# A graph convolution on one core: the last group of edges as one quad, its neighbours placed and added ahead of it, and products of layer 0 ahead of sums

## The chip, the cores and the metric

The kernel runs on one core of a Trainium2 chip. The metric is the device time of one execution in microseconds (us). The core has five engines, each with an instruction stream of its own that runs in order: TensorE (PE; its loads of stationary operands are listed apart as PEld), VectorE (DVE), ScalarE (ACT), GpSimd (POOL) and SyncE (SP, which here only issues transfers). Engines wait for one another on semaphores.

## The reference

```python
def conv(x, W, b, src, dst, norm, n):
    xw = x @ W
    msg = xw[src] * norm[:, None]
    return segment_sum(msg, dst, num_segments=n) + b
...
deg = segment_sum(ones, dst);  dinv = rsqrt(max(deg, 1));  norm = dinv[src] * dinv[dst]
h = conv(x, W1, b1, ...);  h = conv(h, W2, b2, ...);  h = conv(h, W3, b3, ...)
return layernorm(x + h)
```

There are 6250 nodes with 512 numbers each, and 106,250 edges, sorted by destination: 100,000 drawn ones and one loop for each node. Everything is float32.

## The kernel before, in words

Nodes are held in `acc` as 49 tiles of 128 rows; the last tile, number 48 (`TILES - 1`), is short. The kernel multiplies the three weight matrices together beforehand, so that layer 0 needs one matrix product for each tile and layers 1 and 2 need none. A layer is a sum over edges, and it is done in two ways side by side.

**Dense units.** The first tiles (8 in layer 0, 19 in layers 1 and 2) get their sums from counts of edges between tiles, which were stored as bytes in `a_dram`. A unit is one destination tile times a block of source tiles: SP loads the bytes, ACT widens them (L1593), PE multiplies (L1353), DVE adds the result to `acc` (L2199).

**Gathered groups.** All other edges are cut into chunks of 128 edges. A group is 12 consecutive chunks, and a quad is four chunks of one group, each three apart (chunks a, a+3, a+6, a+9 for a = 0, 1, 2). For each chunk POOL gathers 128 rows from `y_dram` into a ring of five quads (L1017); it may run five quads ahead of the sums. PE sums a quad by four products with 32-column one-hot matrices (`sum_quad`, L1240). The k-th chunk of a quad stands at columns 32k to 32k+31 of the array, and three quads add up to the group's sums in one bank. Then the group goes through a chain over three engines: ACT copies the sums out (`copy_slots`, L1542), DVE forms the low part (`split_slots`, L1969), PE places both parts on a node tile with two products (`place_group`, L1251 and L1252), DVE adds the result to two tiles of `acc` (`add_group`, L1987). The group's place is issued after the first sum of the next group.

The last group, number 64, has four chunks only. Before the change they make three quads: one of two chunks and two of one. So layer 0 has 168 quads, layers 1 and 2 have 123 each. Group 63 is made of the quads 162 to 164 in layer 0 and 117 to 119 in layers 1 and 2.

**Finishing a tile.** In layer 0, when all sums of a tile are in, PE turns it (`turn_done_tile`, L1266), ACT copies the turned tile (`keep_turned`, L1499), PE multiplies it by the weights (`multiply_tile`, L1282; for the last tile L1400 and L1404), DVE adds the bias (`bias_rows`, L1996), ACT scales (`scale_rows`, L1503) and SP stores it to `y_dram`. Turn and product use one bank. In layer 1 there is only bias, scale and store. In layer 2 DVE and ACT normalize the tile (`begin_norm` and `finish_norm` on DVE, L2055 to L2067, with a square root on ACT in between, L1524), and SP stores it to `out`.

The order of all this is written out by hand: for every quad q each engine has a list of what it does. Layer 0 also builds the byte counts in windows (PE L1310, DVE L2148 and L2149, ACT L1554). `UNIT0_QUAD`, `UNIT_QUAD`, `window_quad` and `FINISH` say at which quad a unit, a window or a tile is done; they are spread over the number of quads in the layer. A layer's last tile is finished in `last_tile`. The next layer's gathers wait until all 49 tiles are stored, and its first loads wait for the last product of layer 0.

Of the kernel before, what the change touches and what calls it, by code (L numbers as in the profile page):

```python
# [14 lines left out]
P = 128  # L15
EPS = 1e-5
LAYERS = 3
CPQ = 4
# [42 lines left out]
def gcn_three_layers_resnorm(nc, x, src, dst, W1, b1, W2, b2, W3, b3, out):  # L61
# [133 lines left out]
    SPLIT0_QUAD = [UNITS0_FROM - 2 if b < 2 else LOAD0_QUAD[b] + 1 for b in range(PAIRS0)]  # L195

    def units0_at(q):
        return [u for u in range(UNITS0) if UNIT0_QUAD[u] == q]
# [13 lines left out]
    def finish_quads(layer):  # L212

        if layer > 0:
            sparse = [(first_quad(layer, LAST_GROUP[t] + 1), 0, t) for t in range(DENSE, LOOP_TILES)]
            return sorted(sparse + [(UNIT_QUAD[layer][UNITS - DENSE + t] + 1, 1, t) for t in range(DENSE)])
        ready = sorted([(first_quad(0, LAST_GROUP[t] + 1) + 2, 0, t) for t in range(EARLY_DENSE, LOOP_TILES)]
                       + [(UNIT0_QUAD[UNITS0 - EARLY_DENSE + t] + 3, 1, t) for t in range(EARLY_DENSE)])
# [75 lines left out]
    FAR = SHARE + PAIR_REACH - LINE  # L294
    LAST_ROWS = len(quad_chunks(GROUPS - 1, 0)) * WIDE

# [9 lines left out]
    assert all(r * TILE_FACTOR >> TILE_SHIFT == r // PARTS_PER_TILE for r in range(WIN_PARTS)) and P * WIN_BLOCKS * TILE_FACTOR < 1 << 24  # L306
    assert all(sorted(t for q, late, t in finish) == list(range(LOOP_TILES)) for finish in FINISH)
    assert all(LAST_GROUP[t] + 1 < GROUPS for t in range(LOOP_TILES)) and window_quad(WINDOWS - 1) < LAYER_QUADS[0] - 1
    assert all(q < LAYER_QUADS[layer] for layer in range(LAYERS) for q, late, t in FINISH[layer])
# [10 lines left out]
    with ExitStack() as ctx:  # L320
# [423 lines left out]
        def _(sp):  # L744
# [343 lines left out]
        def _(pe):  # L1088
# [139 lines left out]
            def sum_quad(n):  # L1228
                r, (g, a) = n % RING_QUADS, QUAD[n]
                layer = layer_of(g)  # L1230
                opens, closes = a == 0, n + 1 == QUADS_TO[g]
# [5 lines left out]
                for k in range(len(chunks_of(n))):  # L1237
# [17 lines left out]
            def turn_done_tile(t):  # L1255
                turn = TURN_OF[0][t]
                if t < EARLY_DENSE:
# [100 lines left out]
            def dense_layer(layer):  # L1358
                for u in units_at(layer, -1):
                    dense_unit(layer, u)  # L1360
                for q in range(DENSE_QUADS):
                    g, a = QUAD[QUAD_AT[layer] + q]
                    sum_quad(QUAD_AT[layer] + q)
                    if a == 0 and q > 0:
                        place_group(g - 1)
                    for u in units_at(layer, q):
                        dense_unit(layer, u)

            def first_layer():
                for q in range(LAYER_QUADS[0]):  # L1370
                    g, a = QUAD[q]
                    windows, units = windows_at(q), units0_at(q)
                    sum_quad(q)
                    for w in windows[:1]:
# [15 lines left out]
                    for u in units[1:]:  # L1390
                        dense0_unit(u)

            def last_tile(layer):
# [9 lines left out]
                for k in range(FB):  # L1403
                    mm = pe.matmul(ps[:, LAST_PRODUCT_BANK, :], last_turned[:, k * P:(k + 1) * P], w123[:, k, :],  # L1404
                                   start=(k == 0), stop=(k == FB - 1))
                mm.then_inc(tile_multiplied, 1)

# [48 lines left out]
        def _(act):  # L1456
# [138 lines left out]
            def dense_layer(layer):  # L1595
# [7 lines left out]
                for q in range(DENSE_QUADS):  # L1603
# [5 lines left out]
                    if layer == LAYERS - 1:  # L1609
                        for t in finished_at(layer, q - 1)[-1:]:  # L1610
                            root_turn(TURN_OF[layer][t])
                    if QUAD_AT[layer] + q + 1 == QUADS_TO[g]:
# [5 lines left out]
                    if layer < LAYERS - 1:  # L1618
                        for t in finished_at(layer, q):
# [25 lines left out]
            def last_tile(layer):  # L1645
                if layer == 0:
                    act.wait_ge(dense0_done, UNITS0)
                    act.wait_ge(tile_turned, TILES)
                    act.activation(last_turned, ps[:, LAST_TURN_BANK, :], ACT.Copy).then_inc(turn_copied, 1)
                if layer < LAYERS - 1:  # L1650
                    scale_rows(layer, TILES - 1, last_h)
# [32 lines left out]
        def _(dve):  # L1684
# [265 lines left out]
            def stage_places(n):  # L1950
                c = chunks_of(n)[0]
                dve.tensor_tensor(wide_hot[:, n % RING_QUADS, :, :], iota_ps[:, 0:WIDE].unsqueeze(1).broadcast_to([P, CPQ, WIDE]),  # L1952
                                  lo_f[:, c:c + CPW * (CPQ - 1) + 1:CPW].unsqueeze(2).broadcast_to([P, CPQ, WIDE]),
                                  ALU.is_equal).then_inc(hot_ready, 1)
# [247 lines left out]
            def dense_layer(layer):  # L2202
# [7 lines left out]
                for q in range(DENSE_QUADS):  # L2210
# [25 lines left out]
                    for tile in splits_at(layer, q):  # L2236
                        low_part(layer, tile)
                    if n + 1 == QUADS_TO[g]:
                        split_slots(g)
# [7 lines left out]
            def first_layer():  # L2247
                for q in range(LAYER_QUADS[0]):
                    g, a = QUAD[q]
                    for u in units0_at(q - 1)[-2:]:  # L2250
                        add0_unit(u, g - (1 if a == 0 else 0))
                    finish_quad(q)
                    for w in windows_at(q)[HOT_AHEAD:]:
                        stage_window(w)
                    if a == 0 and q > 0:
                        add_group(g - 1)
                    for t in finished_at(0, q):
                        bias_rows(0, t, h_sb, TURN_BANK, TURN_OF[0][t])
                    for u in units0_at(q)[:-2]:
# [7 lines left out]
            def last_tile(layer):  # L2267
                add_group(GROUP_AT[layer + 1] - 1, units_before(layer, BLOCKS) if layer > 0 else 0)
                dve.wait_ge(added, 2 * GROUP_AT[layer + 1])
                if layer < LAYERS - 1:  # L2270
                    bias_rows(layer, TILES - 1, last_h, LAST_PRODUCT_BANK)
# [93 lines left out]
```

## Time and profile before

| | |
|---|---|
| time, median of three runs | 2680.35 us (2677.61 to 2681.23) |
| time of the profiled execution | 2673.63 us |
| its span, from the first to the last instruction | 2671.8 us |
| mean granted clock of TensorE in it | 0.900 |

The span leaves out 1.83 us around the first and the last instruction. In rows of a timeline the first number is the start in us from the span's start, the second the length in us, then engine, line, operation, out<-in and the count of merged instructions; in brackets stands how long the engine had been idle and what ended that. A row by windows has the stretch and its length, then busy time and count of instructions of PE, PEld, DVE, ACT and POOL, then PEclk (the granted clock as a part of 2.4 GHz), the busy share of the DMA engines and what they moved in GB/s.

### The profile page before, as it was taken

To read this page: it belongs to the slowest core of one execution; us is meant where nothing else is said; L and a number is where in the kernel's file an instruction comes from. 1 tells how busy PE (TensorE), PEld (TensorE's weight loads), DVE (VectorE), ACT (ScalarE), POOL (GpSimd) and SP (SyncE) were. 2 spreads that over 40 slices of the span, in tenths; PEclk is the share of its full clock that TensorE was granted. 3 is DMA by queue.
4 is the path that set the end of the run, shared out by engine and by line. 5 is a ranking of instruction groups with operands and counts; after the bars stand their busy time and mean duration, and the time that the engine had idled before them with its cause. 6 is when DMAs were issued, how large, how long until landed. Compare 5 with 4: busy or idle time off the path is not lost. (4 is left out here: it accounts for less than half of the span.)

```text
span 2671.8 us, 32947 instructions
## 1 busy us (share of the span) xinstructions
PE 2127.6 (80%) x10202; PEld 1184.5 (44%) x10202; DVE 1468.4 (55%) x3679; ACT 791.0 (30%) x1502; POOL 1598.7 (60%) x1680
## 2 busy tenths in 40 slices
PE   6735677888888876767988989898679999889886
PEld 6301223444444432224555555555345555555543
DVE  8425665666656653334444444445646656666667
ACT  0403443333333332222323222233322222222221
POOL 0376666666566666625666666666456666666663
PEclk7857888999999898878999999999989999999998
DMA  7755766777677776646776777777767777778875
GB/s 247 253 165 176 230 216 208 207 216 209 186 224 234 226 217 214 206 123 177 215 213 206 215 225 229 229 239 230 221 193 232 235 234 229 248 244 260 249 231 187
DMA packets 286714, 580.98 MB, mean 217 GB/s; under 512 B 72915, under 2 KB 132240, under 8 KB 286544
## 3 DMA queue, kind: packets, MB, share of 16 engines
q0 software_dynamic: 131344, 429.32, 53.5%
q1 hardware_dynamic: 155200, 149.59, 17.1%
q8 instruction: 83, 1.36, 0.2%
q14 instruction: 87, 0.71, 0.1%
HBM read 511.68 MB, written 67.06 MB: 217 GB/s over the span
## 5 line engine op out<-in xcount | busy, mean ns | idle before, releaser
L1017 POOL DMA_INDIRECT ring<-y_dram,kept x1632 | 1569.7, 962 | 942.9 <-issue 437.4
L2199 DVE SCALAR_TENSOR_TENSOR acc<-ps,acc 128x512 f32<-128x512 f32 x494 | 340.7, 690 | 495.8 <-PE ps L1353 257.0
L1240 PE MATMUL ps<-ring,onehot 128*32 128x512 f32 x3264 | 486.0, 652 | 16.5 <-DMA ring<-y_dram,kept 14.8
L1353 PE MATMUL ps<-dense_first,wide_a 128*128 128x512 f32 x1144 | 332.4, 413 | 65.5 <-issue 34.2
L1353 PEld LDWEIGHTS ps<-dense_first,wide_a 128*128 128x128 f32 x1144 | 217.5, 196 | 164.0 <-issue 92.0
L1353 PE MATMUL ps<-dense_next,wide_a 128*128 128x512 f32 x820 | 246.0, 409 | 39.1 <-issue 19.3
L1593 ACT CAST wide_a<-onehot 128x512 fp32r<-128x512 uint8 (+1 forms) x297 | 171.1, 592 | 338.0 <-PE ps L1353 141.0
L1952 DVE TENSOR_TENSOR onehot<-ps,kept 128x128 f32<-128x128 f32 x414 | 117.5, 285 | 268.1 <-remote 170.3
L1353 PE MATMUL ps<-dense_first,y_rows 128*128 128x512 f32 x756 | 221.3, 415 | 42.7 <-DVE acc L2199 26.9
L1282 PE MATMUL ps<-w,w_sb 128*128 128x512 f32 x384 | 198.5, 665 | 28.4 <-issue 21.7
L1310 PE MATMUL ps<-ring,onehot 128*128 128x245 bf16 x494 | 103.3, 303 | 132.3 <-issue 50.0
L1353 PEld LDWEIGHTS ps<-dense_next,wide_a 128*128 128x128 f32 x820 | 153.3, 193 | 118.6 <-issue 69.6
L1554 ACT CAST ring<-ps 128x490 uint8<-128x490 f32 x228 | 154.1, 690 | 158.8 <-remote 75.5
L1987 DVE SCALAR_TENSOR_TENSOR acc<-ps,mask,acc 128x512 f32 x276 | 193.3, 742 | 2.0 <-PE ps L1252 1.8
L1353 PEld LDWEIGHTS ps<-dense_first,y_rows 128*128 128x128 f32 x756 | 144.4, 197 | 111.4 <-issue 54.1
L2186 DVE SCALAR_TENSOR_TENSOR acc<-ps,acc 128x512 f32<-128x512 f32 x200 | 137.6, 688 | 100.4 <-remote 41.6
L1593 ACT CAST y_rows<-onehot 128x512 fp32r<-128x512 uint8 (+1 forms) x197 | 114.5, 593 | 243.7 <-PE ps L1353 95.6
L1353 PE MATMUL ps<-dense_next,y_rows 128*128 128x512 f32 x548 | 162.8, 405 | 15.8 <-issue 11.6
L1310 PEld LDWEIGHTS ps<-ring,onehot 128*128 128x128 bf16 x494 | 33.0, 102 | 303.8 <-issue 196.1
L1542 ACT CAST place_rows<-ps 128x512 fp32r<-128x512 f32 (+1 forms) x138 | 80.4, 583 | 277.2 <-remote 134.1
L1240 PEld LDWEIGHTS ps<-ring,onehot 128*32 128x32 f32 x3264 | 72.6, 113 | 196.5 <-issue 191.9
L1503 ACT ACTIVATE acc<-h_sb,dinv 128x512 f32<-128x512 f32 x96 | 69.4, 723 | 284.4 <-DVE h_sb L1996 220.0
(289 smaller groups left out, 2445.7 us busy)
## 6 DMA issues: line engine op xcount, KB each, us to landing
onehot<-a_dram SPq DMA_DIRECT2D x456, 64.0 KB
ring<-y_dram,kept POOLq DMA_INDIRECT x1632, 5.1
y_dram<-acc SPq DMA_DIRECT2D x99, 256.0 KB
a_dram<-ring SPq DMA_DIRECT2D x19, 784.0 KB
acc<-in_x_dram SPq DMA_DIRECT2D x1, 12288.0 KB
y_dram<-acc SPq DMA_DIRECT2D x12, 1024.0 KB
out_dram<-acc SPq DMA_DIRECT2D x48, 256.0 KB
w_sb<-in_x_dram SPq DMA_DIRECT2D x24, 256.0 KB
```

Of the source, the lines that this page charges most:

```text
L1017: pool.indirect_dma_start(ring[:, s, :], None, y_dram[layer], bass.IndirectOffsetOnAxis(ap=rows, axis=0)).then_inc(done, 16)
L1240: mm = pe.matmul(ps[k * WIDE:(k + 1) * WIDE, g % BANKS, :], wide_hot[:, r, k, :], ring[:, RING_ORDER[r] * CPQ + k, :], start=opens, stop=c ...
L1282: mm = pe.matmul(ps[:, bank, :], turned_sb[:, k * P:(k + 1) * P], w123[:, k, :], start=(k == 0), stop=(k == FB - 1))
L1310: mm = pe.matmul(ps[:, window_bank(w), HALF_AT * h:HALF_AT * h + WIDTH], lo_hot[:, w % HOTS, h, :], v_hot[:, w % HOTS, h, 0:WIDTH], start= ...
L1353: mm = pe.matmul(ps[:, bank, :], wide_slots[n % WIDE_SLOTS][:, P * k:P * (k + 1)], y_parts[(TILES * (layer - 1) + tile) % YSLOTS][:, part, :],
L1542: act.copy(slots_high[0:rows, :], ps[0:rows, g % BANKS, :]).then_inc(slots_copied, 1)
L1554: act.copy(a_rows[:, :, node:node + HALVES * WINDOW].rearrange("p s (h n) -> p h s n", h=HALVES), counted).then_inc(win_kept, 1)
L1593: act.copy(wide_slots[n % WIDE_SLOTS][:, 0:width], a_slots[n % ASLOTS][:, 0:width]).then_inc(a_ready, 1)
L1952: dve.tensor_tensor(wide_hot[:, n % RING_QUADS, :, :], iota_ps[:, 0:WIDE].unsqueeze(1).broadcast_to([P, CPQ, WIDE]), lo_f[:, c:c + CPW * ( ...
L1987: dve.scalar_tensor_tensor(out=rows, in0=ps[:, PLACE_BANK, :], scalar=near, in1=rows, op0=ALU.mult, op1=ALU.add).then_inc(added, 1)
L2186: dve.scalar_tensor_tensor(out=rows, in0=ps[:, DENSE_BANKS[u % 2], :], scalar=0.5, in1=rows, op0=ALU.mult, op1=ALU.add).then_inc(dense0_ad ...
L2199: dve.scalar_tensor_tensor(out=rows, in0=ps[:, UNIT_BANKS[n % len(UNIT_BANKS)], :], scalar=0.5, in1=rows, op0=ALU.mult, op1=ALU.add).then_ ...
```

## The change

The four chunks of group 64 become one quad, for which all three layers need two quads less (166, 121 and 121). In it chunks 0, 1 and 2 stand at columns 0 to 31, one after another, and chunk 3 at columns 32 to 63. All gathers are as many as before.

At the last quad of every layer, PE places group 63 before the last sum, and DVE adds group 63 before it looks at that sum. In layer 1 ACT scales tile 47, and DVE adds its bias, ahead of the last group's copy and split.

In layer 0, from quad 132 on, the product of a finished tile is issued before the quad's sum, and DVE adds its bias before it looks at the sum. Tile 47 leaves the list of tiles that are finished in the loop: it is turned after group 63 was added and before the last sum, and its product is cut in two halves that stand before and after the place of group 64. Its bias, scale and store come in `last_tile`, ahead of tile 48's. Units and windows, being spread over the number of quads, end two quads earlier in layer 0 and in layer 2 and one quad earlier in layer 1.

```diff
     def quad_chunks(own, a):
-        return [c for c in range(group_chunk(own) + a, group_chunk(own + 1), CPW) if c < USED]
+        if own == GROUPS - 1:
+            return list(range(group_chunk(own), USED)) if a == 0 else []
+        return list(range(group_chunk(own) + a, group_chunk(own + 1), CPW))
...
-    UNITS_TO = [0, DENSE_QUADS - 6, DENSE_QUADS - LAST_WINDOW]
+    UNITS_TO = [0, DENSE_QUADS - 5, DENSE_QUADS - LAST_WINDOW]
...
-    LOOP_TILES = TILES - 1
+    LOOP_TILES = [TILES - 2, TILES - 1, TILES - 1]
...
             def last_tile(layer):
                 t = TILES - 1
+                if layer == 0:
+                    store(layer, t - 1)
...
-                    mm = pe.matmul(ps[k * WIDE:(k + 1) * WIDE, g % BANKS, :], wide_hot[:, r, k, :], ring[:, RING_ORDER[r] * CPQ + k, :],
-                                   start=opens, stop=closes, tile_position=(0, k * WIDE), skip_group_check=True)
+                    window, turn = divmod(c - group_chunk(own_of(g)), CPW)
+                    at = window * WIDE
+                    mm = pe.matmul(ps[at:at + WIDE, g % BANKS, :], wide_hot[:, r, k, :], ring[:, RING_ORDER[r] * CPQ + k, :],
+                                   start=(turn == 0), stop=(turn == CPW - 1 or c + 1 == USED), tile_position=(0, at), skip_group_check=True)
...
                 for q in range(DENSE_QUADS):
                     g, a = QUAD[QUAD_AT[layer] + q]
+                    last = q == DENSE_QUADS - 1
+                    if last:
+                        place_group(g - 1)
                     sum_quad(QUAD_AT[layer] + q)
-                    if a == 0 and q > 0:
+                    if a == 0 and q > 0 and not last:
                         place_group(g - 1)
...
                 for q in range(LAYER_QUADS[0]):
                     g, a = QUAD[q]
                     windows, units = windows_at(q), units0_at(q)
+                    late = q > LAST_UNIT0_QUAD
+                    if late:
+                        for t in finished_at(0, q):
+                            multiply_tile(TURN_OF[0][t], TURN_BANK)
+                    if q == LAYER_QUADS[0] - 1:
+                        place_group(g - 1)
+                        turn_done_tile(TILES - 2)
+                        sum_quad(q)
+                        continue
                     sum_quad(q)
...
-                    for t in finished_at(0, q):
-                        multiply_tile(TURN_OF[0][t], TURN_BANK)
+                    if not late:
+                        for t in finished_at(0, q):
+                            multiply_tile(TURN_OF[0][t], TURN_BANK)
...
             def last_tile(layer):
-                place_group(GROUP_AT[layer + 1] - 1)
                 if layer > 0:
+                    place_group(GROUP_AT[layer + 1] - 1)
                     return
+                pe.wait_ge(turn_copied, TILES - 1)
+                multiply_part(TURN_BANK, turned_sb, range(0, FB // 2))
+                place_group(GROUP_AT[1] - 1)
+                multiply_part(TURN_BANK, turned_sb, range(FB // 2, FB))
                 pe.wait_ge(added, 2 * GROUP_AT[1])
                 pe.wait_ge(dense0_added, UNITS0)
...
+                    if q == LAYER_QUADS[0] - 1:
+                        keep_turned(TILES - 2)
                     if q + 1 == QUADS_TO[g]:
                         copy_slots(g)
...
-                    finish_quad(n)
+                    last = q == DENSE_QUADS - 1
+                    if not last:
+                        finish_quad(n)
                     if a == 0 and q > 0:
                         add_group(g - 1, units_before(layer, 0) + units, residuals)
...
+                    if last:
+                        finish_quad(n)
                     if n + 1 == QUADS_TO[g]:
                         split_slots(g)
```

## Rows read from the trace of the kernel before

**Rows 1.** The page, busy time of each engine over the span.
```profile
PE 2127.6 (80%) x10202; PEld 1184.5 (44%) x10202; DVE 1468.4 (55%) x3679; ACT 791.0 (30%) x1502; POOL 1598.7 (60%) x1680
```

**Rows 2.** Windows: layer 0 with units, layer 0 after them, the middle of layer 1.
```profile
430.00:968.00 538.00, 445.51 (x2026) 229.24 (x2022) 333.69 (x875) 201.81 (x426) 341.76 (x352) 0.94 0.72 216
975.00:1147.00 172.00, 118.79 (x482) 44.12 (x474) 62.95 (x210) 44.50 (x74) 105.79 (x111) 0.85 0.66 201
1215.00:1900.00 685.00, 606.73 (x2824) 375.53 (x2820) 324.10 (x586) 200.24 (x349) 440.35 (x463) 0.96 0.73 222
```

**Rows 3.** Timeline of POOL in layer 1: first gather, and the first of quad 120.
```profile
1180.80 0.94 POOL L1017 DMA_INDIRECT ring<-y_dram,kept  x1 [32.19 <-DMA y_dram<-acc]
...
1895.30 0.94 POOL L1017 DMA_INDIRECT ring<-y_dram,kept  x1 [2.21 <-remote]
```

**Rows 4.** Timeline of layer 0's tail, from the sum of quad 160.
```profile
1131.09 1.07 PE L1240 MATMUL ps<-ring,onehot 128*32 128x512 f32 x8
...
1139.89 6.47 PE L1282 MATMUL ps<-w,w_sb 128*128 128x512 f32 x8 [3.62 <-ACT w_sb L1499]
...
1146.30 1.06 PE L1240 MATMUL ps<-ring,onehot 128*32 128x512 f32 x8
...
1151.90 3.70 PE L1282 MATMUL ps<-w,w_sb 128*128 128x512 f32 x8
...
1157.09 0.47 PE L1251 MATMUL ps<-place_rows 128*128 128x512 f32 x1 [0.51 <-issue]
...
1159.55 0.66 PE L1266 MATMUL ps<-ident,acc 128*128 128x128 f32 x4 [0.79 <-DVE acc L1987]
...
1160.14 1.04 PE L1240 MATMUL ps<-ring,onehot 128*32 128x512 f32 x2
...
1166.30 0.46 PE L1251 MATMUL ps<-place_rows 64*128 64x512 f32 x1 [1.48 <-issue]
...
1168.76 0.66 PE L1400 MATMUL ps<-ident,acc 128*128 128x128 f32 x4 [1.76 <-DVE acc L1987]
...
1170.16 6.70 PE L1404 MATMUL ps<-w,w_sb 128*128 128x512 f32 x8 [0.75 <-ACT w_sb L1649]
...
1178.50 0.34 SPq L806 DMA_DIRECT2D y_dram<-acc  x1
```

**Rows 5.** Windows: products of tiles 46 and 47, and of tile 48.
```profile
1151.00:1165.00 14.00, 12.52 (x38) 4.07 (x38) 4.14 (x10) 3.08 (x5) 0.00 (x0) 1.00 0.19 78
1170.00:1177.00 7.00, 6.70 (x8) 2.52 (x8) 0.04 (x1) 0.11 (x1) 0.00 (x0) 0.56 0.00 0
```

**Rows 6.** Timeline of layer 1's tail: a scale, two copies, last place and store.
```profile
1906.00 0.72 ACT L1503 ACTIVATE acc<-h_sb,dinv 128x512 f32<-128x512 f32 x1 [3.21 <-DVE h_sb L1996]
...
1908.23 0.56 ACT L1542 CAST place_rows<-ps 128x512 fp32r<-128x512 f32 x1
...
1913.48 0.56 ACT L1542 CAST place_rows<-ps 64x512 fp32r<-64x512 f32 x1
...
1914.86 0.46 PE L1251 MATMUL ps<-place_rows 64*128 64x512 f32 x1 [2.70 <-DVE place_rows L1969]
...
1918.83 0.35 SPq L806 DMA_DIRECT2D y_dram<-acc  x1
```

**Rows 7.** Timeline of layer 2's tail, from the place of group 62.
```profile
2643.90 0.72 PE L1251 MATMUL ps<-place_rows 128*128 128x512 f32 x1 [3.42 <-issue]
...
2652.91 0.69 DVE L2199 SCALAR_TENSOR_TENSOR acc<-ps,acc 128x512 f32<-128x512 f32 x1
...
2655.24 0.68 DVE L1969 TENSOR_TENSOR place_rows<-ps,place_rows 128x512 fp32r<-128x512 f32 x1
...
2656.65 1.90 PE L1240 MATMUL ps<-ring,onehot 128*32 128x512 f32 x4
...
2663.10 0.68 DVE L1969 TENSOR_TENSOR place_rows<-ps,place_rows 64x512 fp32r<-64x512 f32 x1
...
2668.86 0.34 SPq L948 DMA_DIRECT2D out_dram<-acc  x1
```

More of the change, by code:

```diff
@@ L214, in finish_quads @@
         if layer > 0:
-            sparse = [(first_quad(layer, LAST_GROUP[t] + 1), 0, t) for t in range(DENSE, LOOP_TILES)]
+            sparse = [(first_quad(layer, LAST_GROUP[t] + 1), 0, t) for t in range(DENSE, LOOP_TILES[layer])]
             return sorted(sparse + [(UNIT_QUAD[layer][UNITS - DENSE + t] + 1, 1, t) for t in range(DENSE)])
-        ready = sorted([(first_quad(0, LAST_GROUP[t] + 1) + 2, 0, t) for t in range(EARLY_DENSE, LOOP_TILES)]
+        ready = sorted([(first_quad(0, LAST_GROUP[t] + 1) + 2, 0, t) for t in range(EARLY_DENSE, LOOP_TILES[0])]
                        + [(UNIT0_QUAD[UNITS0 - EARLY_DENSE + t] + 3, 1, t) for t in range(EARLY_DENSE)])
@@ L294, in gcn_three_layers_resnorm @@
     FAR = SHARE + PAIR_REACH - LINE
-    LAST_ROWS = len(quad_chunks(GROUPS - 1, 0)) * WIDE
+    LAST_CHUNKS = USED - group_chunk(GROUPS - 1)
+    LAST_ROWS = -(-LAST_CHUNKS // CPW) * WIDE
+    assert 0 < LAST_CHUNKS <= CPQ <= CHUNKS - group_chunk(GROUPS - 1)
     assert CPS * N == EDGES and TILES * P - N < P
@@ L306, in gcn_three_layers_resnorm @@
     assert all(r * TILE_FACTOR >> TILE_SHIFT == r // PARTS_PER_TILE for r in range(WIN_PARTS)) and P * WIN_BLOCKS * TILE_FACTOR < 1 << 24
-    assert all(sorted(t for q, late, t in finish) == list(range(LOOP_TILES)) for finish in FINISH)
-    assert all(LAST_GROUP[t] + 1 < GROUPS for t in range(LOOP_TILES)) and window_quad(WINDOWS - 1) < LAYER_QUADS[0] - 1
+    assert all(sorted(t for q, late, t in finish) == list(range(LOOP_TILES[layer])) for layer, finish in enumerate(FINISH))
+    assert all(LAST_GROUP[t] + 1 < GROUPS for t in range(LOOP_TILES[LAYERS - 1])) and window_quad(WINDOWS - 1) < LAYER_QUADS[0] - 1
     assert all(q < LAYER_QUADS[layer] for layer in range(LAYERS) for q, late, t in FINISH[layer])
@@ L1236, in sum_quad @@
                     pe.wait_ge(gathered[r], landed(n))
-                for k in range(len(chunks_of(n))):
+                for k, c in enumerate(chunks_of(n)):
                     if closes_layer(n):
                         pe.wait_ge(last_gathered[k], 16 * (layer + 1))
-                    mm = pe.matmul(ps[k * WIDE:(k + 1) * WIDE, g % BANKS, :], wide_hot[:, r, k, :], ring[:, RING_ORDER[r] * CPQ + k, :],
-                                   start=opens, stop=closes, tile_position=(0, k * WIDE), skip_group_check=True)
+                    window, turn = divmod(c - group_chunk(own_of(g)), CPW)
+                    at = window * WIDE
+                    mm = pe.matmul(ps[at:at + WIDE, g % BANKS, :], wide_hot[:, r, k, :], ring[:, RING_ORDER[r] * CPQ + k, :],
+                                   start=(turn == 0), stop=(turn == CPW - 1 or c + 1 == USED), tile_position=(0, at), skip_group_check=True)
                 mm.then_inc(summed, 1)
@@ L1255, in turn_done_tile @@
             def turn_done_tile(t):
-                turn = TURN_OF[0][t]
+                turn = TURN_OF[0].get(t, t)
                 if t < EARLY_DENSE:
@@ L1391, in first_layer, with multiply_part @@
                         dense0_unit(u)
+            def multiply_part(bank, rows, parts):
+                for k in parts:
+                    mm = pe.matmul(ps[:, bank, :], rows[:, k * P:(k + 1) * P], w123[:, k, :], start=(k == 0), stop=(k == FB - 1))
+                if FB - 1 in parts:
+                    mm.then_inc(tile_multiplied, 1)
             def last_tile(layer):
-                place_group(GROUP_AT[layer + 1] - 1)
                 if layer > 0:
+                    place_group(GROUP_AT[layer + 1] - 1)
                     return
+                pe.wait_ge(turn_copied, TILES - 1)
+                multiply_part(TURN_BANK, turned_sb, range(0, FB // 2))
+                place_group(GROUP_AT[1] - 1)
+                multiply_part(TURN_BANK, turned_sb, range(FB // 2, FB))
                 pe.wait_ge(added, 2 * GROUP_AT[1])
@@ L1402, in last_tile @@
                 pe.wait_ge(turn_copied, TILES)
[L1403 to L1406, printed above, removed]
+                multiply_part(LAST_PRODUCT_BANK, last_turned, range(FB))
             def any_tile_product(t):
@@ L1611, in dense_layer @@
                             root_turn(TURN_OF[layer][t])
+                    last = layer < LAYERS - 1 and q == DENSE_QUADS - 1
+                    if last:
+                        for t in finished_at(layer, q):
+                            scale_rows(layer, t, h_sb, TURN_OF[layer][t])
                     if QUAD_AT[layer] + q + 1 == QUADS_TO[g]:
@@ L1617, in dense_layer @@
                             root_turn(TURN_OF[layer][t])
-                    if layer < LAYERS - 1:
+                    if layer < LAYERS - 1 and not last:
                         for t in finished_at(layer, q):
@@ L1649, in last_tile @@
                     act.activation(last_turned, ps[:, LAST_TURN_BANK, :], ACT.Copy).then_inc(turn_copied, 1)
+                    scale_rows(layer, TILES - 2)
                 if layer < LAYERS - 1:
@@ L2237, in dense_layer @@
                         low_part(layer, tile)
+                    if last:
+                        finish_quad(n)
                     if n + 1 == QUADS_TO[g]:
@@ L2251, in first_layer @@
                         add0_unit(u, g - (1 if a == 0 else 0))
+                    late, last = q > LAST_UNIT0_QUAD + 1, q == LAYER_QUADS[0] - 1
+                    if late:
+                        for t in finished_at(0, q):
+                            bias_rows(0, t, h_sb, TURN_BANK, TURN_OF[0][t])
+                    if last:
+                        add_group(g - 1)
                     finish_quad(q)
@@ L2254, in first_layer @@
                         stage_window(w)
-                    if a == 0 and q > 0:
+                    if a == 0 and q > 0 and not last:
                         add_group(g - 1)
-                    for t in finished_at(0, q):
-                        bias_rows(0, t, h_sb, TURN_BANK, TURN_OF[0][t])
+                    if not late:
+                        for t in finished_at(0, q):
+                            bias_rows(0, t, h_sb, TURN_BANK, TURN_OF[0][t])
                     for u in units0_at(q)[:-2]:
@@ L2269, in last_tile @@
                 dve.wait_ge(added, 2 * GROUP_AT[layer + 1])
+                if layer == 0:
+                    bias_rows(0, TILES - 2, h_sb, TURN_BANK)
                 if layer < LAYERS - 1:
```

6 lines of the change are left out of this document (4 added, 2 removed).

## The prediction, on record before the result was known

> **What bounds the kernel now.** I read the page first, for the busy shares: no engine is full over the span, PE comes nearest with 80% [rows 1]. Then the windows by stage. In the middle of layer 1 PE is busy 606.73 of 685 us (89%). In layer 0 it is busy 83% of the time while units run and 69% after them [rows 2]. So layers 1 and 2 have little idle PE in their middles and layer 0 has some. Then POOL's timeline: the 480 gathers between the two rows of [rows 3] took 1895.30 - 1180.80 = 714.5 us, 5.95 us for a quad. This is near the pace of the whole middle, too. Two paces are thus close together, that of PE's stream and that of the gathers, and the trace does not show plainly which leads. That is the main unknown below. Last I read the ends of the three layers, row by row, because nothing overlaps there: all engines wait for one chain through copy, split, place and add, and in layers 0 and 1 the next layer waits for its store [rows 4, 6, 7].
>
> **Layer 0's tail.** Before, I follow it from the product of tile 46, which runs 1151.90 to 1155.60, to the store of tile 48 at 1178.50. After, that product stands ahead of the sum of quad 164. It can begin some 0.2 us earlier (the sum no longer covers the copy in front of it) and ends at 1155.4. The sum then takes 1.06, until 1156.46, and copy, split and the start of the place need 1.38 more (1913.48 to 1914.86 in [rows 6]). Place 63 begins at 1157.85 where it began at 1157.09: 0.8 us later.
>
> From place 63, called P, the old path to the store is 1178.50 - 1157.09 = 21.41 us [rows 4]. The new one goes so. Place to turn of tile 47: 2.46 (1157.09 to 1159.55). The last sum can start 0.59 behind the turn (1159.55 to 1160.14). Its cost is new: a sum of one chunk takes 1.04 [rows 4], two of one column group in a row take 1.90 [rows 7], so each further chunk at the same columns costs 0.86, and three take 2.76; the fourth stands at other columns and overlaps. Sum ends at P + 5.8. The first half of product 47 covers P + 5.8 to P + 7.65 (half of 3.70), and copy and split of group 64 lie beside it (1.38). Place 64, two products of 0.46 that overlap in part, until P + 8.4; the second half until P + 10.25, with the add of group 64 beside it (place to turn, 1166.30 to 1168.76, is 2.46). Turn of tile 48 to its product 1.40 (1168.76 to 1170.16). The product took 6.70 before; bias, scale and the issue of the store 1.64 (1176.86 to 1178.50).
>
> Why was that product so slow? Tiles 46 and 47 took 3.70 for the same eight matmuls, at a granted clock of 1.00, and tile 48 6.70 at 0.56, near the lower of the two levels, after a stretch in which PE mostly waited [rows 4, 5]. After the change PE is busy nearly without a break from P + 2.5 to P + 10.9, so I take 3.70. The store is then at P + 17.0: 4.4 us less, and 3.6 with the later P. With 6.70 it would be 0.6. Bias, scale and store of tile 47 hide behind the turn and product of tile 48; without that cover they would add 1.64.
>
> The Trainium skill speaks against the last quad: by TensorE: Matmul & The Clock Gate, Part 3 (The mechanism), small matmuls overlap because they stand at different places of the array, and three of the four chunks now share one. By its rule, three whole spans of 1.04 would stand in a row, 3.1 us and not 2.76, and the terms of layers 0 and 2 would be 0.4 us worse each. The trace agrees in kind: 1.07 for four chunks at four places [rows 4], and 1.90 for two at one [rows 7].
>
> **Layer 0 ahead of its tail.** Units and windows end two quads earlier, so the same work lies in fewer quads. Best end: the gathers keep their pace and PE's extra work falls into idle time; then quad 160 is summed at 1131.09 as before. From there turn, copy, product 45 and sum 161 need some 7.1 us (1.07 + 1.40 + 3.70 + about 1), so quad 162 is summed at 1138.2, not at 1146.30: 8.1 less. In between stood a wait of 3.62 us and a product of 6.47 [rows 4], both of which the old order had behind the sum. Worst end: the two quads are worked off at PE's own rate (118.79 us busy over about 28 quads, 4.2 each, 8.4 less), which the 7.1 of the two added quads gives back; and the new order uncovers the copy ahead of the 15 products from quad 133 to 161, 0.74 each (1.40 - 0.66), as the sum that lay beside it now comes later. That is about +10. Against it the windows' products no longer wait behind a late bias. I take -1.5: between the ends, a little towards the gain, since PE is idle 31% in this stretch [rows 2].
>
> **Layer 1.** Units end one quad earlier. In the old tail ACT still scaled tile 18 when group 63 was summed: the scale of tile 46 ended at 1906.72, the copy began at 1908.23 [rows 6]. After, tile 18 is done a quad earlier and the copy need not wait: 1.5 less. The other side is that place 62 now has one more tile in front of it: 1.5 plus a unit's add of 0.69 [rows 7], less one sum of 1.07 that went behind it, +1.1. Net -0.4 if work is conserved. If the gathers pace the layer, the quad itself is gained: -5.95 + 2.2 - 1.5 = -5.2. The longer last sum lies behind the scale of tile 47, which the copy of group 64 waited for before too (1913.48). I take -1.5.
>
> **Layer 2.** At the same place 62, the chain to the last normalization gets shorter: one turn of unit add, finish and begin on DVE less ahead of split 63 (1.4 of the 2.33 between 2652.91 and 2655.24; the rest is a wait for the square root that stays). From split 63 to split 64 it was 7.86 (2655.24 to 2663.10), with three normalizations in between. Now place 63, the sum of 2.76 and the copy set it: 0.78 + 0.7 + 2.76 + 0.7 = 4.95, 2.9 less. Split 64 to the store, 5.76, stays [rows 7]. So -4.3. But two more tiles are worked off ahead of place 62: 2 x 2.33, less two sums of 1.07, +2.5. Net -1.8. Best end, paced by gathers: place 62 moves by -11.9 + 4.7, in all -11.5. Worst end: each of the two quads costs a whole 5.95 less its sum, +9.8 - 4.3 = +5.5. I take -2.
>
> **The rest.** Two quads less for a layer take away six builds of one-hot matrices and their waits, off the path on DVE. The last quad's four gathers may start earlier; their data lies in the ring some 10 us before its sum, so nothing comes of it.
>
> **Sum.** -3.6 - 1.5 - 1.5 - 2 = -8.6 us. Against the profiled execution's 2673.63 us that is 2665.0; against the median of 2680.35, which is 6.7 above it, 2671.8 us.
>
> **The rivals.**
> *Paced by gathers.* All three middles take the best end: -3.6 - 8.1 - 5.2 - 11.5 = -28, 2652 us. For it speaks the steady 5.95 us for a quad; against it PE's 89% in layer 1.
> *Nothing measurable.* Work is conserved and only the tails count, or product 48 stays at the lower level: -3.6 + 0 - 0.4 - 1.8 = -5.8, with the slow product -2.8, 2677.5 us. The Trainium skill (TensorE: Matmul & The Clock Gate, What's actually happening) has the clock throttled until activity releases it. The trace agrees, with 3.70 and 6.70 for equal products [rows 4].
> *Slower.* The order from quad 132 on: 15 products wait for their copy in the open. At 0.74 each this is +11 in layer 0 and, with -5.8 for the tails, +5 or more, 2686 us. It decides as soon as more than half of the 15 pay it (0.74 x 8 = 5.9). PE's idle 31% speaks against it, that PE is on the chain there speaks for it.
>
> **How the numbers follow.** About 0.2% (5.4 us) is what a measurement of this kernel can tell from no change. My forecast, -5.4 to -16, has 0.43; the pacing by gathers beyond that 0.12; nothing measurable 0.27; slower 0.18. So faster 0.55, same 0.27, slower 0.18. The likeliest case alone reaches from 2664 to 2675. The range takes most of the first rival and the slower one to +6: 2659 to 2686.
>
> **What would show it.** In the profile after: L1404 at about 3.7 us in all and a store of tile 48 some 17 us behind place 63; the last L1240 of each layer at 2.7 to 2.8 us; in layer 1 the copy of group 63 right behind the scale of tile 46; in layer 2 some 20.5 us from place 62 to the first store of the last tile (24.96 before). I am wrong if sums in layer 0 from quad 132 on come at a slower pace than before, if L1404 stays at 6.7, or if place 62 in layer 2 comes more than 4 us later than now, counted from the layer's first gather.

## The result

The changed kernel takes 2694.25 us (median of nine runs, 2683.38 to 2707.17). The kernel before, run beside it, takes 2677.12 us (median of ten). The ratio is 1.0066 with a 95% interval of 1.0046 to 1.0086: it is slower by some 18 us, and above the predicted range. The profiled execution has a span of 2692.9 us, 21.1 us longer than the one before.

**The page of the changed kernel** shows no busier engine [rows 1]; PE has 17 us more for the same number of matmuls, at a mean granted clock of 0.893 instead of 0.900.
```profile
PE 2144.6 (80%) x10202; PEld 1187.3 (44%) x10202; DVE 1471.8 (55%) x3673; ACT 790.9 (29%) x1502; POOL 1600.2 (59%) x1680
```

**Windows of the changed kernel**: layer 0 with units, layer 0 after them, the middle of layer 1. The first and the third are as before [rows 2]. In the second PE is busy for 63% of the time, where it was 69%, at a clock of 0.80 where it was 0.85, and the DMA share falls from 0.66 to 0.61.
```profile
430.00:962.00 532.00, 440.82 (x1999) 224.06 (x1998) 333.66 (x873) 200.64 (x423) 334.55 (x346) 0.93 0.72 215
976.00:1168.00 192.00, 121.08 (x478) 44.95 (x470) 61.75 (x200) 41.80 (x72) 106.69 (x113) 0.80 0.61 188
1234.00:1919.00 685.00, 611.79 (x2828) 376.18 (x2820) 323.72 (x585) 200.75 (x349) 441.24 (x463) 0.96 0.73 222
```

So the loss is looked for behind layer 0's units. There 16 tiles are multiplied, one for every second quad, from the dense tile 0 to tile 46. **Timeline of the changed kernel, PE's products in that stretch** (the first, the last, and seven between; in brackets how long PE had been idle, and for whom):
```profile
970.61 3.70 PE L1292 MATMUL ps<-w,w_sb 128*128 128x512 f32 x8 [0.69 <-issue]
998.74 6.24 PE L1292 MATMUL ps<-w,w_sb 128*128 128x512 f32 x8 [0.69 <-ACT w_sb L1529]
1025.30 6.61 PE L1292 MATMUL ps<-w,w_sb 128*128 128x512 f32 x8 [6.15 <-ACT w_sb L1529]
1065.60 5.24 PE L1292 MATMUL ps<-w,w_sb 128*128 128x512 f32 x8 [8.43 <-ACT w_sb L1529]
1106.52 5.26 PE L1292 MATMUL ps<-w,w_sb 128*128 128x512 f32 x8 [12.53 <-issue]
1118.86 3.70 PE L1292 MATMUL ps<-w,w_sb 128*128 128x512 f32 x8 [0.73 <-ACT w_sb L1529]
1136.58 5.58 PE L1292 MATMUL ps<-w,w_sb 128*128 128x512 f32 x8 [9.99 <-ACT w_sb L1529]
1161.30 5.17 PE L1292 MATMUL ps<-w,w_sb 128*128 128x512 f32 x8 [4.00 <-ACT w_sb L1529]
1172.76 3.70 PE L1292 MATMUL ps<-w,w_sb 128*128 128x512 f32 x8 [0.69 <-ACT w_sb L1529]
```
**The same in the kernel before**, the first of its 16; the last is the product at 1151.90 in [rows 4].
```profile
969.95 3.60 PE L1282 MATMUL ps<-w,w_sb 128*128 128x512 f32 x8
```
Two things are to be seen. From the first product to the last there are 15 periods: (1151.90 - 969.95) / 15 = 12.13 us before, (1172.76 - 970.61) / 15 = 13.48 us after. That is 20.2 us in all, nearly the whole loss. And every product now has a wait in front of it. Most are 0.7 us, a bare copy; five are 4.00 to 12.53 us, 41.1 us together.

**Groups by line, the products of tiles 0 to 46 in the changed kernel, then those of tiles 0 to 47 in the kernel before**: PE's idle time in front of them over the whole kernel grew from 28.4 to 49.2 us, and the part that waited for ACT's copy from 6.6 to 34.6.
```profile
L1292 PE MATMUL ps<-w,w_sb 128*128 128x512 f32 x376 | 200.1, 682 | 49.2 <-ACT w_sb L1529 34.6 <-issue 14.6
```
```profile
L1282 PE MATMUL ps<-w,w_sb 128*128 128x512 f32 x384 | 198.5, 665 | 28.4 <-issue 21.7 <-ACT w_sb L1499 6.6
```

**Timeline of the changed kernel, layer 0's tail**: place of group 63, turn of tile 47, last sum, first half of product 47, place of group 64, product of tile 48, stores of tiles 47 and 48 (the second is issued at 1192.67 + 5.03 - 0.34 = 1197.36), first gather of layer 1. It answers to [rows 4].
```profile
1178.93 0.47 PE L1261 MATMUL ps<-place_rows 128*128 128x512 f32 x1 [1.48 <-issue]
1181.39 1.12 PE L1276 MATMUL ps<-ident,acc 128*128 128x128 f32 x4 [1.76 <-DVE acc L2025]
1182.44 3.91 PE L1250 MATMUL ps<-ring,onehot 128*32 128x512 f32 x8
1186.28 1.98 PE L1418 MATMUL ps<-w,w_sb 128*128 128x512 f32 x4
1188.19 0.49 PE L1261 MATMUL ps<-place_rows 64*128 64x512 f32 x1
1192.09 3.70 PE L1418 MATMUL ps<-w,w_sb 128*128 128x512 f32 x8 [0.75 <-ACT w_sb L1685]
1192.67 5.03 SPq L812 DMA_DIRECT2D y_dram<-acc  x2
...
1199.66 0.95 POOL L1025 DMA_INDIRECT ring<-y_dram,kept  x1 [34.12 <-DMA y_dram<-acc]
```
From place 63 to the store it is 18.43 us, where it was 21.41. From product 46 to that place it is 6.17 (1172.76 to 1178.93), where it was 5.19. So the tail gains 2.0 us.

**Timeline of the changed kernel, layer 1's tail**: place 62, the sums behind it, copy and place of group 63, last sum, copy of group 64, store, first gather of layer 2. It answers to [rows 6].
```profile
1923.07 0.77 PE L1261 MATMUL ps<-place_rows 128*128 128x512 f32 x1 [3.81 <-issue]
1924.19 3.64 PE L1250 MATMUL ps<-ring,onehot 128*32 128x512 f32 x16
1927.90 0.59 ACT L1572 CAST place_rows<-ps 128x512 fp32r<-128x512 f32 x1 [0.39 <-PE ps L1250]
1929.31 0.76 PE L1261 MATMUL ps<-place_rows 128*128 128x512 f32 x1 [1.48 <-issue]
1930.43 3.67 PE L1250 MATMUL ps<-ring,onehot 128*32 128x512 f32 x8
1934.16 0.58 ACT L1572 CAST place_rows<-ps 64x512 fp32r<-64x512 f32 x1 [0.41 <-PE ps L1250]
1939.52 0.35 SPq L812 DMA_DIRECT2D y_dram<-acc  x1
...
1941.80 0.95 POOL L1025 DMA_INDIRECT ring<-y_dram,kept  x1 [21.49 <-DMA y_dram<-acc]
```

**Timeline of the changed kernel, layer 2's tail**: place 62, split 63, last sum, split 64, first store of the last tile. It answers to [rows 7].
```profile
2667.64 0.77 PE L1261 MATMUL ps<-place_rows 128*128 128x512 f32 x1 [5.41 <-issue]
...
2677.73 0.68 DVE L2007 TENSOR_TENSOR place_rows<-ps,place_rows 128x512 fp32r<-128x512 f32 x1
...
2679.14 4.46 PE L1250 MATMUL ps<-ring,onehot 128*32 128x512 f32 x8
...
2684.34 0.68 DVE L2007 TENSOR_TENSOR place_rows<-ps,place_rows 64x512 fp32r<-64x512 f32 x1 [2.37 <-ACT place_rows L1572]
...
2689.64 1.08 SPq L956 DMA_DIRECT2D out_dram<-acc  x2
```

**Windows of the changed kernel, the last sum of each layer**: it takes 3.91, 3.67 and 4.46 us, and the clock (the number behind POOL's) is at its lower level for a good part of each.
```profile
1182.44:1186.35 3.91, 3.91 (x10) 0.83 (x9) 0.00 (x0) 0.60 (x1) 0.00 (x0) 0.70 0.00 0
1930.43:1934.10 3.67, 3.67 (x9) 0.76 (x8) 2.42 (x4) 0.72 (x1) 0.00 (x0) 0.74 0.00 0
2679.14:2683.60 4.46, 4.46 (x9) 0.79 (x8) 2.50 (x5) 0.00 (x0) 0.00 (x0) 0.62 0.05 19
```

Between the first gathers of layers 1 and 2 it is 742.14 us (740.32 before), and from there to the end 751.1 (750.7 before). The account of the two profiles: first product behind the units +0.7, the 15 periods +20.2, layer 0's tail -2.0, layer 1 +1.8, layer 2 +0.4, together +21.1.

### The profile page after: what moved, and what is told of

It is laid out like the page before. It is cut to its first block and busy times, and to the rows that moved or that the text cites. A ratio compares the mean times of both kernels' runs of the same rounds, so it can differ in the third digit from the quotient of the medians.

```text
span 2692.9 us, 32933 instructions
## 1 busy us (share of the span) xinstructions
PE 2144.6 (80%) x10202; PEld 1187.3 (44%) x10202; DVE 1471.8 (55%) x3673; ACT 790.9 (29%) x1502; POOL 1600.2 (59%) x1680
## 5 line engine op out<-in xcount | busy, mean ns | idle before, releaser
L1250 PE MATMUL ps<-ring,onehot 128*32 128x512 f32 x3264 | 500.4, 663 | 20.2 <-DMA ring<-y_dram,kept 18.6
L1292 PE MATMUL ps<-w,w_sb 128*128 128x512 f32 x376 | 200.1, 682 | 49.2 <-ACT w_sb L1529 34.6
L2187 DVE TENSOR_SCALAR ring<-onehot 128x246 bf16<-128x246 bf16 x494 | 153.0, 313 | 0.0
```

Of the source, the lines that this page charges most:

```text
L1250: mm = pe.matmul(ps[at:at + WIDE, g % BANKS, :], wide_hot[:, r, k, :], ring[:, RING_ORDER[r] * CPQ + k, :], start=(turn == 0), stop=(turn ...
L1292: mm = pe.matmul(ps[:, bank, :], turned_sb[:, k * P:(k + 1) * P], w123[:, k, :], start=(k == 0), stop=(k == FB - 1))
L2187: one = dve.tensor_scalar(v_hot[:, w % HOTS, h, 0:HOT], v_iota[:, 0:HOT], v_cols[:, at:at + 1], None, ALU.is_equal)
```

## The experiments

The first guess was that products ahead of sums stop the gathers, because a ring slot comes free only when its quad is summed (theory G in the expectations). Its rivals were the open copy of the prediction (C) and the smaller number of quads (Q). The kernel before took medians from 2644 to 2683 us in the different sets of runs, so what is compared are ratios to its runs in the same set, with 95% intervals. In all these kernels DVE's bias moves along with the product; the two were not tried apart.

**1. Sums ahead of products again.**
```diff
-                    late = q > LAST_UNIT0_QUAD
+                    late = False
```
(and the same on DVE)

> The changed kernel with one part undone: in layer 0 the product of a finished tile and its bias stand behind the sum of the quad again, as in the kernel before; the one quad at the end of each layer, the order around it and the earlier end of the units stay. Theory G (gathers): in that stretch the sums set when ring slots come free, so a product of 3.7 to 6.6 us ahead of a sum stops the gathers for that time; the 15 periods from one product to the next took 13.48 us with it and 12.13 without. Then this run is 20 us faster than the changed kernel, about 2675 us, level with the kernel before (2677). Theory C (copies, the rival of the prediction): only the copy in front of each product, 0.74 us, comes into the open; then 11 us faster, 2683. Theory Q (fewer quads): the order has no part, the same windows and units in fewer quads cost the time; then it stays at 2694.

Measured: 0.9997 (0.9976 to 1.0019), 2679.4 beside 2681.12 us; a second time (experiment 11) 0.9998 (0.9979 to 1.0016). The period is (1150.97 - 974.13) / 15 = 11.79 us. PE timeline: the first and last product, and the last sum of layer 0; then windows, the last sums of layers 0, 1 and 2; then its group by line.
```profile
974.13 3.60 PE L1292 MATMUL ps<-w,w_sb 128*128 128x512 f32 x8
...
1150.97 3.70 PE L1292 MATMUL ps<-w,w_sb 128*128 128x512 f32 x8
...
1159.21 2.76 PE L1250 MATMUL ps<-ring,onehot 128*32 128x512 f32 x8
```
```profile
1159.21:1161.97 2.76, 2.76 (x10) 0.67 (x9) 0.00 (x0) 0.60 (x1) 0.00 (x0) 1.00 0.00 0
1909.35:1912.11 2.76, 2.76 (x9) 0.60 (x8) 2.42 (x4) 0.17 (x1) 0.00 (x0) 1.00 0.00 0
2655.12:2659.50 4.38, 4.38 (x9) 0.83 (x8) 2.50 (x5) 0.00 (x0) 0.00 (x0) 0.62 0.05 18
```
```profile
L1292 PE MATMUL ps<-w,w_sb 128*128 128x512 f32 x376 | 193.8, 664 | 31.3 <-ACT w_sb L1529 16.0 <-issue 15.2
```
The order of product and sum, with that of bias and sum, is the whole loss. Theory Q falls. The rest of the change neither gains nor loses what can be measured.

**2. The order alone, in the kernel before.** The mirror image: products and biases ahead of the sums in quads 134 to 166, nothing else.
```diff
+                    late = UNIT0_QUAD[-1] < q < LAYER_QUADS[0] - 1
+                    if late:
+                        for t in finished_at(0, q):
+                            multiply_tile(TURN_OF[0][t], TURN_BANK)
                     sum_quad(q)
...
```
(and the same on DVE; behind the sum they stand only where `late` is false)

> The kernel before with one part of the change alone: in layer 0, from the quad behind the last unit to the last but one, products and biases go ahead of the sums. Quads, tails and units are those of the kernel before. Theory G: 15 periods of 13.5 instead of 12.1 us, so 20 us slower than the kernel before, about 2697 us. Theory C: 11 us slower, 2688. Theory Q: no change, 2677.

Measured: 1.0061 (1.0039 to 1.0083). The period is 13.27 us (971.25 to 1170.35). The group by line has 32.1 us of waiting for copies, as the changed kernel.
```profile
L1282 PE MATMUL ps<-w,w_sb 128*128 128x512 f32 x384 | 205.7, 686 | 56.4 <-ACT w_sb L1504 32.1 <-issue 24.3
```

**3. Half of the products.** `late = q > 148`.

> The changed kernel, with products ahead of sums only from quad 149 on, so for 8 of the 16 tiles. Theory G: the cost follows the number of products, half of the 20 us stays, about 2684 us. Theory C: half of 11 us comes back, 2688. Theory Q: 2694. If only the first or only the last products of the stretch mattered, it would be near 2694 or 2675.

Measured: 1.0039 (1.0016 to 1.0062), between the two ends; 12.61 us for a period (968.86 to 1157.94). The dose fits, but the two halves of the stretch don't differ in this one profile (12.62 and 12.58), although only the second has its products ahead of the sums; so it says nothing on single products.

**4 and 5. Half of the bytes**, in the changed kernel and in the kernel of experiment 1. In layer 0 behind its last unit the gathers fetch half of each row, and of other nodes: the result leaves out half of those neighbours' features.
```diff
...
-                pool.indirect_dma_start(ring[:, s, :], None, y_dram[layer],
+                    pool.indirect_dma_start(ring[:, s, 0:D // 2], None, y_dram[layer].rearrange("r (h d) -> (r h) d", h=2),
...
```
(the old line stays for all other quads)


> The changed kernel, and the gathers of layer 0 behind the last unit fetch 256 of the 512 columns of a row, so half of the neighbours' features of those quads is left out (and the rows are those of other nodes). Same number of gathers, sums, products and waits. Theory G: the traffic of the gathers lies in the path of this stretch and the product ahead of the sum only makes it stop. Then the period from product to product falls from 13.48 to 10 to 11.5 us, and the run to about 2655 us. Theory C: the chain turn, copy, product in front of the sum sets the pace by itself; then it stays at 2690 or above.

> The same halved gathers in the kernel with the sums ahead of the products (the first experiment). Theory G: 11.79 us for a period falls to 10 to 10.5, about 2655 us, and the order costs under 8 us against the run before this one, since there is no traffic left to stop. Theory C: the order costs 15 to 20 us here as well.

Measured: 1.0088 (1.0072 to 1.0105) and 0.9976 (0.9955 to 0.9997). The periods are 13.77 us (959.91 to 1166.47) and 11.75 us (960.18 to 1136.43), as with whole rows. Windows, one of each kernel: the DMA share is 0.34 and 0.41, where it was 0.61 in the changed kernel.
```profile
976.00:1130.00 154.00, 92.89 (x356) 35.22 (x356) 49.55 (x164) 32.95 (x55) 80.05 (x85) 0.79 0.34 101
```
```profile
976.00:1130.00 154.00, 111.73 (x456) 41.26 (x458) 56.11 (x185) 40.89 (x67) 98.93 (x104) 0.87 0.41 127
```
Their groups by line: 42.9 us of waiting for the copy, and 5.3.
```profile
L1297 PE MATMUL ps<-w,w_sb 128*128 128x512 f32 x376 | 198.4, 677 | 58.0 <-ACT w_sb L1534 42.9 <-issue 15.1
```
```profile
L1297 PE MATMUL ps<-w,w_sb 128*128 128x512 f32 x376 | 190.7, 655 | 13.9 <-issue 8.7 <-ACT w_sb L1534 5.3
```
The bytes are not in the path: without half of them the order costs as much as ever. This leaves the number of gathers as it was, and so POOL's pace of issuing them. That is answered by the trace of the changed kernel: for each of the quads 134 to 164, the last landing that it shows of the quad's gathers lies at least 10.0 us ahead of the row of its sum. The sums did not wait for gathers, and theory G falls.

**6. Each product one quad later**, still ahead of a sum.
```diff
+    def multiplied_at(q):
+        if q <= LAST_UNIT0_QUAD or q > LAST_LATER:
+            return finished_at(0, q)
+        return finished_at(0, q - 1) if q - 1 > LAST_UNIT0_QUAD else []
...
-                        for t in finished_at(0, q):
+                        for t in multiplied_at(q):
                             multiply_tile(TURN_OF[0][t], TURN_BANK)
```


> The changed kernel, with each product of the stretch behind layer 0's last unit moved one quad further back: it still stands ahead of a sum, but now the sum of a quad lies between the transposes and it, so that its copy is made in the meantime. If the copy in front of the product, in the open, is what costs (theory C), the 15 us come back: about 2679 us. If a product ahead of a sum costs by its own length, whatever was copied (theory G in its simple form), it stays at 2690 or above.

Measured: 0.9969 (0.9949 to 0.9989). All of the loss is gone. What differs from the changed kernel is that a sum and a window's products lie between the transposes and the product, and the copy is made meanwhile: PE waits for it 3.2 us in the whole kernel.
```profile
L1299 PE MATMUL ps<-w,w_sb 128*128 128x512 f32 x376 | 191.8, 658 | 18.0 <-issue 14.8 <-ACT w_sb L1536 3.2
```
This fits theory C, with a larger price. It is no new test of whether a product ahead of a sum costs by its own length: seen from the sums, the product stands in the same gap as in experiment 1, behind the sum of its own quad and ahead of the next.

**7. Four column places for the last quad**, on top of experiment 1; the slots' places are set to fit.
```diff
-                    at = window * WIDE
+                    alone = own_of(g) == GROUPS - 1
+                    at = (k if alone else window) * WIDE
```


> The first experiment's kernel (sums ahead of products), and the four chunks of the last quad each at a column place of their own, with the slots' places set for it; nothing left out. The last sum took 3.9, 3.7 and about 4.4 us in the three layers of the changed kernel where the prediction had 2.76. If these sums lie on the path, they fall to 1.1 to 2 us each, and the run is 5 to 8 us faster than the first experiment, 2672 to 2675 us. If copies and scales beside them set the end anyway, it stays at 2679.

Measured: 0.9955 (0.9938 to 0.9972), and again, in one set with the kernel of experiment 1, 0.9973 (0.9954 to 0.9991), where that kernel had 0.9998. Windows, the last sums of the three layers: 1.94, 1.07 and 1.81 us, at clocks of 0.51, 1.00 and 0.55.
```profile
1151.67:1153.61 1.94, 1.94 (x10) 0.28 (x9) 0.00 (x0) 0.60 (x1) 0.00 (x0) 0.51 0.00 0
1893.31:1894.38 1.07, 1.07 (x9) 0.15 (x8) 0.96 (x3) 0.00 (x0) 0.00 (x0) 1.00 0.00 0
2631.36:2633.17 1.81, 1.81 (x9) 0.16 (x8) 1.55 (x3) 0.00 (x0) 0.00 (x0) 0.55 0.13 49
```
Both measurements are faster than the kernel before, but the gain over experiment 1 is not shown: in the common set the intervals overlap, and the medians are 2676.65 and 2677.37 us. In the two profiles the way from place 63 to the store is 0.6 us shorter in layer 0, 0.3 longer in layer 1 and 1.9 shorter in layer 2 than in experiment 1: 2.2 us in all, some 0.1%.

**8. Both repairs** (6 and 7).

> The changed kernel with both repairs: products of layer 0's last stretch one quad later (so each copy is made beside a sum), and the four chunks of the last quad at four column places. Each alone was measured against the kernel before: 0.9969 with the first alone, and 0.9955 with the second beside the old order. If copies in the open and last sums are the two things that cost, both gains add up: 0.993 to 0.996 of the kernel before. If the runs of the two earlier kernels only lay well, it is near 0.998.

Measured: 0.9970 (0.9950 to 0.9990). The gains did not add up within what can be measured; beside experiment 6 the spread sum shows nothing here. How much it is worth stays open between 0 and 0.4%.

**9. Units of layers 1 and 2 as before**, on top of 8: `UNITS_TO` and `LAST_TO` raised by 1 and 2 quads.

> The kernel of the run before this one, and units of layers 1 and 2 end at the same quads as in the kernel before (1 and 2 quads later than in the changed kernel). The prediction had +1.1 us for layer 1 and +2.5 us for layer 2 ahead of the last places, since as many tiles had to be done in fewer quads, and took back 1.5 and 4.3 us in the tails for the same reason. If that is right, this run is about 1 to 2 us slower or equal; if the earlier end only costs, it is 3 to 4 us faster.

**10. Units of layer 0 as before**, on top of 8: `UNITS0_TO = LAYER_QUADS[0] - 8 - 3 * EARLY_DENSE`.

> The kernel of the first run of this group, and layer 0's units end at quad 133 again, as in the kernel before, two quads later than in the changed kernel. The prediction gave the earlier end anything from 8.1 us of gain to 10 us of loss. In the changed kernel the first product behind the units came 0.7 us later than before, so the earlier end brought nothing there: then this run is level with the first of the group, within 2 us.

Measured: 0.9959 (0.9934 to 0.9984) and 0.9975 (0.9956 to 0.9993), beside 0.9970 of experiment 8. Where the units end makes no difference that can be told.

**11 and 12. Experiments 1 and 7 again**, in one set.

> The kernel of the first experiment (sums ahead of products, last quad at two column places) once more, beside the next run on the same chip. As before: within 0.2% of the kernel before.

> The same with the last quad at four column places. From the tails of its first profile, place of the group in front to the store was 2.2 us shorter in layer 0, 1.1 us in layer 1 and 2.0 us in layer 2 than in the changed kernel: 5 us, 0.2%, faster than the run before this one, if nothing behind the tails gives it back; level with it, if the ratio of 0.9955 of its first measurement only lay well.

The results stand with experiments 1 and 7. Experiments 6 to 10 and 12 are all faster than both kernels; the two best, 7 and 9, at 0.9955 to 0.9973 and 0.9959, can't be told apart.

## Why the prediction was wrong

**The step that failed** is "Layer 0 ahead of its tail": the -1.5 us, and in it the "0.74 each (1.40 - 0.66)" for an uncovered copy. The rival "Slower" had the edit, the place and one half of the mechanism, the copies in the open. It had the price at 11 us, took 5.8 off for the tails, and had a chance of 0.18. Its sign came true: the sums from quad 132 on come at a slower pace. The profile has 20.2 / 15 = 1.35 us for each product. The runs have 1.0066 - 0.9997 = 0.69% of 2677 us, 18 us, or 1.2 us each. The working priced a bare copy, and rightly: all 16 products wait at least 0.69 us, 11.0 us together. But it set gains against them that did not come, and it put long waits at nothing. Eleven of the 16 waits are bare copies, 8 us together; the other five take 41 us. Beyond the bare copies PE is idle in front of products for 49.2 - 11.0 = 38.2 us, and in the kernel before it was 28.4 us in all. So some 10 us are growth of long waits. A row at hand gave a hint: PE waited 3.62 us in front of product 45 [rows 4] although a sum had been put between.

**The gain of the earlier end**, down to -8.1 us, did not come: the first product behind the units stood at 970.61, with two quads less of units in front, where it had stood at 969.95. With the sums first (experiment 1) the last product stood at 1150.97, only 0.9 us earlier than in the kernel before. Experiment 10 agrees.

**Layer 0's tail**: -3.6 predicted, -2.0 found. Product 48 took 3.70 us instead of 6.70, as foreseen, and the turn was 2.46 us behind the place. Place 63 came 1.0 us later from its product, as worked out (0.8 later, from a product 0.2 earlier). The last sum took 3.91 instead of 2.76, and the transposes before it 1.12 instead of 0.66. The rule of adding 0.86 for each further chunk was right: 2.76 us twice in experiment 1, at a clock of 1.00. What was left out is the clock, at 0.70 in that sum. The waits for the place and the add do not explain it by themselves: in experiment 1 PE was idle for as long in front of them (1.49 and 1.76 us, here 1.48 and 1.76), the clock stayed at 1.00, and from place 63 to the store it was 16.83 us, where 17.0 was predicted. In layer 2 of experiment 1 the same sum took 4.38 us at 0.62. The Trainium skill's rule (TensorE: Matmul & The Clock Gate, Part 3, The mechanism), that products overlap by their different places in the array, would have made it three whole spans, 3.1 us, as the prediction read it; the measured 2.76 at full clock decides against that reading, though spreading the chunks over four places (1.07 us) bears out the rule in kind.

**Layer 1**: -1.5 predicted, +1.8 found. Place 62 came 1.5 us later, counted from the layer's first gather (+1.1 predicted). But the copy of group 63 came only 0.7 us earlier behind it, not 1.5, as it now waited for the sums (1927.90), which ran at a clock of 0.50. And "the longer last sum lies behind the scale of tile 47" failed: at 3.67 us it outlasted the scale, and the copy at 1934.16 waited for PE. From place 63 to place 64 it is 6.25 us where it was 5.24.

**Layer 2**: -2 predicted, +0.4 found. Place 62 came 3.1 us later (+2.5 predicted). From it to the store it is 22.00 us, not 24.96, so the tail gave 3.0 and not 4.3: from split to split 6.61 instead of the 4.95 worked out, again the sum, 4.46. That the front gives back what the tail gains was right for layer 2; in layer 1 the tail gained nothing. How the sums of these layers come out is below what a single profile tells: experiment 2, with layer 1 as before, has 745.6 us for it (1199.65 to 1945.24), 5.3 more than the kernel before.

**The rival "paced by gathers"** is out: layers 1 and 2 took 1.8 and 0.4 us more with two quads less, where it had 5.2 and 11.5 less, and in layer 0's stretch the gathers land long before their sums.

**Open** is what makes the five long waits. It is not the copy itself. By the semaphore events in the trace the transposes in front of these five copies were done 3.3 to 11.9 us later than their rows have it, and ACT began the copy 0.02 to 1.2 us after that. And ACT, DVE and POOL were held up together, by the sum in front of the transposes. **Timeline of the changed kernel ahead of the product at 1106.52**: that sum, then ACT's copy of it, DVE's next step and POOL's next gather, which all wait for it.
```profile
1092.07 1.06 PE L1250 MATMUL ps<-ring,onehot 128*32 128x512 f32 x8
...
1100.15 0.59 ACT L1572 CAST place_rows<-ps 128x512 fp32r<-128x512 f32 x1 [6.50 <-remote]
1100.15 0.29 DVE L1990 TENSOR_TENSOR onehot<-ps,kept 128x128 f32<-128x128 f32 x1 [7.09 <-remote]
1100.38 0.95 POOL L1025 DMA_INDIRECT ring<-y_dram,kept  x1 [1.11 <-remote]
```
The mark "remote" means that the trace does not show what ended the wait. In all five cases DVE and ACT woke within 0.06 us of each other and POOL 0.2 us later, 4.0 to 7.8 us after the end that PE's rows have for the sum (those ends are modelled). So PE's own work came late there, or its rows stand too early. The kernel before and experiment 1 have such stretches too (DVE idle for 7.80 us before 1070.12, and for 7.88 before 1074.59). Half of the gathers' bytes do not remove them; no other cause was tried, and why they cost more with the products ahead is not shown.

## What to carry to other kernels

Where an instruction waits for another engine's answer, the work between the request and it hides the wait. Moved ahead of that work in an in-order queue, it waits in the open, and all that stands behind it waits too. What counts is not where the product stands but what lies between the request and it. The bare length of the answer is the least that such a move costs: here it was 11 us of some 20, and the rest came from stretches in which PE was late for a cause that stays open. And a short step in a tail has two prices: the same sum took 2.76 us at a clock of 1.00 and 3.67 to 4.46 us at 0.74 to 0.62.

## What the hardware showed that was not expected

- Gathers of half the bytes (1 KB instead of 2 KB for a row) moved 127 GB/s with sums first, at a DMA share of 0.41, and left the period at 11.75 us (11.79 with whole rows).
- Four chunks of the last quad take 2.76 us at a clock of 1.00 and 4.46 at 0.62 with three of them at one column place, and 1.07 at 1.00 or 1.94 at 0.51 with four places.
- The kernel before took a median of 2644 and 2647 us in two sets of runs, and of 2677 to 2683 us in the others: 1.1 to 1.5% between them, more than the effect under study.
